# Masked attention: the routed experts' rows are scaled on ScalarE and summed on TensorE

### Which function is being tuned?

```python
selected = jnp.einsum('ted,te->td', expert_out, gates)     # two experts a row
x = (shared + selected)
...
q, k, v = x_normed @ Wq, context @ Wk, context @ Wv         # 16 heads of 8
scores = jnp.einsum('bhid,bhjd->bhij', q, k) * scale
scores = jnp.where(context_mask[:, None, None, :], scores, max_neg)
out = jnp.einsum('bhij,bhjd->bhid', jax.nn.softmax(scores, axis=-1), v)
x = x + out.reshape(B, N, DIM) @ Wo
```

### What does the change do?

ScalarE multiplies the two gathered row blocks of a batch by their gates in place (`scale_rows`). TensorE adds them up in PSUM by two matmuls with the identity (`merge`), for batches 0 to 4 in bank 7 and for the others in the free columns of bank 2. VectorE adds that sum to `X` with one instruction. One batch is combined in a step, and norm groups are of two batches from the third batch on. `banks_free` waits for more, and small copies of VectorE go. The lines of TensorE's, ScalarE's and VectorE's programs:

```diff
@@ TensorE: banks_free(b)
                     pe.wait_ge(n_z, 2 * (B + min(b, NB)))
                     if b > 3:
                         pe.wait_ge(L.x_out, b - 3)
+                    if L.mask:
+                        pe.wait_ge(combined, COMBINE0[1] + 2 * min(b + 4, NB))
@@ TensorE: weigh(b, 0) of the first batch
-                        elif L.n == 2:
+                        elif L.mask:
+                            pe.wait_ge(combined, COMBINE0[1] + 2 * 5)
+                        else:
                             pe.wait_ge(shared_done, 4 * (SH1.groups0 + 4))
@@ TensorE
+                def merge(b, out_of):
+                    if L.mask and b < NB:
+                        pe.wait_ge(n_scaled, b + 1)
+                        if b > 0:
+                            pe.wait_ge(combined, COMBINE0[1] + 2 * b)
+                        for k in range(2):
+                            last = mm(out_of, ident[:, :], got3[2 * b + k], start=(k == 0), stop=(k == 1))
+                        last.then_inc(n_merged, 1)
...
+                for b in range(2):
+                    merge(b, bank[7][:, 0:P])
                 for b in range(2):
                     turn_x(b)
                     query(b)
                 scores(0)
+                for b in range(2, 5):
+                    merge(b, bank[7][:, 0:P])
                 for t in range(NB + 2):
...
                     banks_free(t + 1)
                     if t >= 2:
                         project(t - 2)
+                    merge(t + 5, bank[2][:, 3 * P:4 * P])
                     if t + 1 < NB:
                         scores(t + 1)
@@ ScalarE
+                def scale_rows(b):
+                    if L.mask and b < NB:
+                        for k in range(2):
+                            n = 2 * b + k
+                            act.wait_ge(gathered3[n % 16], 16 * (n // 16 + 1))
+                            last = a(got3[n], got3[n], ACT.Copy, scale=rc[f"gate{k + 1}"][:, b:b + 1])
+                        last.then_inc(n_scaled, 1)
+
                 act.preload_act_table(ACT.Exp)
+                for b in range(2):
+                    scale_rows(b)
                 turned_x(0)
                 query(0)
                 turned_x(1)
+                for b in range(2, 6):
+                    scale_rows(b)
                 for t in range(NB + 2):
...
                     if t + 2 < NB:
                         turned_x(t + 2)
+                    scale_rows(t + 6)
@@ VectorE: combine(b)
-                    for k in range(2):
-                        j = 2 * b + k
-                        dve.wait_ge(gathered3[j % 16], 16 * (j // 16 + 1))
-                        xb = X[:, b * D:(b + 1) * D]
-                        stt(xb, got3[j], rc[f"gate{k + 1}"][:, b:b + 1], xb, ALU.mult, ALU.add).then_inc(combined, 1)
-                        dve.wait_ge(combined, COMBINE0[R.n] + 2 * b + k + 1)
-                    v.tensor_copy(carry[:, :], g_mv[:, 0, 0:1])
+                    dve.wait_ge(n_merged, b + 1)
+                    xb = X[:, b * D:(b + 1) * D]
+                    out_of = bank[7][:, 0:P] if b < 5 else bank[2][:, 3 * P:4 * P]
+                    tt(xb, xb, out_of, ALU.add).then_inc(combined, 2)
+                    dve.wait_ge(combined, COMBINE0[R.n] + 2 * b + 2)
@@ VectorE: what follows normalise in step t
-                    todo = {0: tiles(2, 3) + [(norm_group, (2, 2, n_xn))], 1: tiles(4, 5) + [(norm_group, (4, 2, n_xn))],
-                            2: tiles(6, 7), 3: [(norm_group, (6, 2, n_xn))] + tiles(8), 4: tiles(9, 10, 11),
-                            5: [(norm_group, (8, 4, n_xn))], 6: tiles(12, 13), 7: tiles(14), 8: tiles(15),
-                            9: [(norm_group, (12, 4, n_xn))]}
+                    todo = {0: tiles(2, 3) + [(norm_group, (2, 2, n_xn))] + tiles(4)}
+                    for t in range(1, NB - 4):
+                        todo[t] = tiles(t + 4) + ([(norm_group, (t + 3, 2, n_xn))] if t % 2 else [])
```

More of the change, by code:

```diff
@@ L359, in build @@
         n_q_psum, n_q = sem("n_q_psum"), sem("n_q")
+        n_scaled, n_merged = sem("n_scaled"), sem("n_merged")
         n_s, n_z, n_p = sem("n_s"), sem("n_z"), sem("n_p")
```

### What does the profiler show before the change?

One profiled execution on the slowest core, in us unless ns is written; L12 is line 12 of the kernel. 1 busy time (PEld: TensorE's weight loads), 2 busy tenths in 40 slices (PEclk: granted clock), 3 DMA queues, 4 the chain that ended last, 5 costly groups with the idle time before them and its releaser, 6 DMA issues.

```text
span 1196.0 us, 16800 instructions
## 1 busy us (share of the span) xinstructions
PE 925.4 (77%) x5201; PEld 662.1 (55%) x5202; DVE 643.4 (54%) x1783; ACT 457.9 (38%) x992; POOL 368.4 (31%) x441
## 2 busy tenths in 40 slices
PE   4989997899995767677879973859985688967870
PEld 4546665654583645554467863536664567754440
DVE  1337878520015999985577761303334788664341
ACT  4655553376632332232236642413322344531220
POOL 5013333154024545433012310451114533105125
PEclk8999999899996779887889996779998698978895
DMA  7724452106653222220000002511111100001112
GB/s 206 233 78 169 143 168 65 36 36 228 239 154 90 56 78 77 73 78 1 1 1 1 2 7 85 191 51 47 46 48 37 35 14 10 1 1 39 46 46 72
DMA packets 90268, 89.38 MB, mean 75 GB/s; under 512 B 10167, under 2 KB 77499, under 8 KB 87739
## 3 DMA queue, kind: packets, MB, share of 16 engines
q1 hardware_dynamic: 76675, 45.94, 13.4%
q0 software_dynamic: 9104, 21.25, 5.5%
q10 hardware_dynamic: 4424, 21.34, 4.7%
HBM read 50.01 MB, written 37.22 MB: 73 GB/s over the span
## 4 chain that ended last, share of the span: by engine, by line
PE 52%; DVE 23%; issue 6%; POOL 6%; ACT 5%; DMA 4%; ACTq 2%; SPq 1%; POOLq 0%; DVEq 0%
PE psum L900 6%; PE psum L1168 5%; PE psum L887 5%; PE psum L1029 5%; POOL rows L764 4%; PE psum L1185 4%; DVE rs L1840 4%; PE psum L1016 3%; PE psum L950 3%; DVE RA L1834 3%; PE psum L916 2%; DVE X L1857 2%; PE psum L1311 2%; PE psum L1176 2%; ACTq L1688 2%
## 5 line engine op out<-in xcount | busy, mean ns | idle before, releaser
L695 POOL TENSOR_TENSOR RA<-RA,rs_w 128x616 f32<-128x616 f32 x64 | 99.3, 1553 | 227.8 <-DVE rs_w L1841 227.8
L1385 ACT ACTIVATE RH<-psum 128x384 f32<-128x384 f32 (+6 forms) x236 | 103.3, 477 | 95.0 <-PE psum L1016 42.4
L916 PE MATMUL psum<-R,xnT 128*128 128x308 f32 x256 | 95.0, 515 | 33.3 <-DVE RA L1834 30.8
L764 POOL DMA_INDIRECT rows<-XN,to_row x80 | 77.0, 962 | 127.1 <-DVE texp L2007 103.6
L2069 DVE COPY RH<-psum 128x512 f32<-128x512 f32 (+1 forms) x62 | 37.0, 596 | 107.4 <-PE psum L1176 105.1
L916 PEld LDWEIGHTS psum<-R,xnT 128*128 128x128 f32 x256 | 55.6, 230 | 63.1 <-issue 52.3
L1840 DVE TENSOR_REDUCE rs<-RA 128x8 f32<-128x616 f32 x64 | 75.6, 1182 | 25.4 <-ACT RA L1446 25.3
L887 PE MATMUL psum<-RH,CT 97*128 97x512 f32 (+1 forms) x160 | 78.0, 614 | 8.5 <-ACT RH L1385 6.0
L1029 PE MATMUL psum<-RH,R 128*72 128x128 f32 x640 | 83.4, 281 | 0.0
L791 POOL DMA_DIRECT2D outs<-row_out x62 | 33.6, 541 | 147.0 <-DVE row_out L2076 147.0
L1385 ACT ACTIVATE R<-psum 128x385 f32<-128x385 f32 (+2 forms) x114 | 59.6, 528 | 49.0 <-issue 19.7
(11 more groups left out here) (274 smaller groups left out, 1854.3 us busy)
## 6 DMA issues: line engine op xcount, KB each, us to landing
RP<-u SPq DMA_DIRECT2D x32, 576.0 KB, 4.2
u<-RV ACTq DMA_DIRECT2D x10, 1024.0 KB, 4.2
u<-RM ACTq DMA_DIRECT2D x8, 1024.0 KB, 4.0
RW<-in_L_ffn_w_dram SPq DMA_DIRECT2D x16, 256.0 KB, 2.9
R<-in_L_ffn_experts_w_dram SPq DMA_DIRECT2D x16, 256.0 KB, 3.3
outs<-row_out POOLq DMA_DIRECT2D x62, 64.0 KB, 1.8
rows<-zero_tile POOLq DMA_DIRECT2D x1, 2560.0 KB, 19.5
R<-in_L_ffn_Wl_ND2H_dram SPq DMA_DIRECT2D x1, 2048.0 KB, 11.1
```

Source lines behind the costliest of these rows:

```text
L695: g.tensor_tensor(z, z, spread(rs, 2, NK), ALU.mult).then_inc(pn_ready, 1)
L764: g.indirect_dma_start(R.rows[:, :], bass.IndirectOffsetOnAxis(ap=to_row[k][:, t:t + 1], axis=0), XN[:, t * D:(t + 1) * D], None).then_inc ...
L916: last = mm(bank[u][:, 0:QW], xnT[b % 2][:, :], T_all[:, b * KW + u * QW:b * KW + (u + 1) * QW], start=True, stop=True)
L1385: return a(o, i, ACT.Copy)
```

### What were the times without the change?

| what | value |
|---|---|
| runs, us | 1195.8, 1199.95, 1200.5 |
| profiled execution, us | 1197.61 |
| span of the profile, us | 1196.0 |
| busy over the span: PE, DVE, ACT, POOL | 925.4, 643.4, 457.9, 368.4 us |
| 970 to 980 us: PE, DVE busy | 6.68, 9.55 us of 10 |
| 1030 to 1040 us: PE, DVE busy | 10.00, 6.53 us of 10 |
| granted clock, 920 to 940 us and 1030 to 1040 us | 0.50 and 1.00 |

### What was expected?

VectorE was taken to bound masked attention up to scores(12), TensorE late in it, with VectorE's order deciding. Scores(0) to scores(12) summed to 101 us instead of 96.0, 5 us slower: 1205 us, between 1193 and 1215.

### Did it help?

New time over old: 1.0063, so slower.

Seven runs took 1202.15 to 1208.86 us, median 1206.89 us; seven of the kernel before 1193.37 to 1201.98 us, median 1200.27 us. The ratio is 1.0063, with a 95% interval of 1.0037 to 1.0090. The profiled execution took 1206.0 us.

The account below looks back on a forecast made before the run.

Parts of the forecast that it names:

- VectorE saves about 8 us and gives back about 6 us to smaller norm groups: Masked attention: one addition and fewer copies save VectorE 0.5 us a batch, 8 us; two more norm groups return 6 us.
- Scores(t+1) is held until combine(t+4), behind add_y and normalise, and this decides: Masked attention: scores(t+1), formerly waiting 3.2 us for two softmax halves, now also waits for combine(t+4), 4.7 us.
- A step without a norm group takes 6.0 us, one with it 9.1 us, 7.5 us on average: Steps 3 to 11 of masked attention: closed loop of about 6.0 us, with a norm group 9.1 us, average 7.5 us.
- little: Masked attention: unsized small addition to the 101 us, for TensorE at the lower clock in its new gaps.
- Step 0 holds scores(1) back by about 4 us: Step 0 of masked attention: scores(1) waits behind norm group 2 and combine(4), about 4 us.
- 101 us from scores(0) to scores(12) where 96.0 stood: Masked attention, scores(0) to scores(12): summed to 101 us against 96.0 us before, last steps unchanged.
- The other side: Steps 1 to 11: TensorE stays fed, 6.6 us a step, stage 10 us shorter, 1190 us; faster by over 0.5%: 0.2.

### Why was the prediction right, and where it was not?

The forecast was 1205 us, 5 us slower, for the reason that most of VectorE's saving would be given back and the order of its work would decide; measured were 1206.89 us where the kernel before took 1200.27 us, 6.6 us slower.

The main cause of the measured outcome: the change puts `combine` (the addition of a batch's expert rows to `X`) of one batch into every step of VectorE's program, behind `normalise` (the division by the softmax's sums), which itself waits for TensorE, and ahead of the norm group and the next softmax, which TensorE waits for. So the two engines take turns in a loop of two steps, 17.0 us long, where two steps of the kernel before took 15.7 us on average (steps 1 to 11). With `combine` moved ahead of `normalise`, in step 0 also ahead of the norm group, and nothing else changed, the kernel took 1196.17 us where the kernel before took 1196.21 us: the loss is gone. In the profiled executions the stage, from first gather to last addition, took 150.3 to 152.7 us in the three kernels with one batch a step and `combine` late, and 136.5 to 142.3 us in the kernel before and the four others.

- *VectorE saves about 8 us and gives back about 6 us to smaller norm groups.* As work both sizes were off: the addition took 0.28 us for two times 0.35 us as foreseen, but VectorE's busy time fell by 6.1 us net and not by 2. Splitting the groups of four in the kernel before raised it by 3.6 us (643.4 to 647.0 us), and from there to the changed kernel, with the same groups, it fell by 9.7 us. As cost the 6 us did not come: the kernel before with its groups of four split into groups of two took 1195.94 us against 1200.7 us, no loss (ratio 0.9984, 0.9954 to 1.0014). Busy time was not the measure here; where it stands in the loop was.
- *Scores(t+1) is held until combine(t+4), behind add_y and normalise, and this decides.* Half right. The place of `combine` decides; the loss does not need the wait. In the changed kernel TensorE did stand idle for `combine`, 9.7 us in nine projections and 5.7 us in four merges. But the kernel before with only the new list of steps, and no added wait, was as slow as the changed kernel (1206.77 us against 1196.21 us), and the wait on top of it added 1.0 us by the medians, 2.9 us by the ratios, less than the intervals can tell apart. With `combine` moved ahead in the kernel with only the new list, it took 1194.69 us against 1200.7 us. The forecast named the path from `normalise` through `combine` to the scores, and left out the path from `normalise` through `combine` and the norm group to the next softmax, which exists without the wait.
- *A step without a norm group takes 6.0 us, one with it 9.1 us, 7.5 us on average.* Too short, above all without a group: from softmax to softmax such steps took 6.9 to 7.4 us, those with a group 9.4 to 9.7 us (8.6 us in the last), two in a loop 17.0 us, and steps 1 to 11 8.4 us each. (For steps 3 to 11, five of them with a group, the two kinds give 7.7 us on average; 7.5 us is their plain mean.) The "little" that the forecast allowed for the lower clock is the mis-sized term: in a loop of the changed kernel from 964 to 981 us the scores of a batch took 1.00 us behind their mask, the next transposes 1.47 us and the first part of the weighing 1.25 us, and 0.52, 0.81 and 0.87 us in a late step at full clock. That is 1.5 us of the 1.9 us by which the loop exceeded 15.1 us.
- *Step 0 holds scores(1) back by about 4 us.* From softmax(0) to softmax(1) it was 4.5 us, 12.8 us where 8.3 stood; scores(1) themselves began 12.7 us after scores(0) where 5.95 stood, but in the kernel before they had lain ready for 2.4 us until VectorE came to them. Putting combine(4) ahead of the norm group brought 2.2 us of it back in the trace.
- *101 us from scores(0) to scores(12) where 96.0 stood.* It was 105.1 us. The stage grew by 11.7 us in the profiled execution, more than the 6.6 us by which the runs moved; the profile of before entered the stage 5.2 us later, which other executions of the same code did not. The total came out near its forecast although the sum for the stage was too small by 4 us, so its closeness is in part luck.
- *The other side: even spreading keeps TensorE fed, steps come down to VectorE's own 6.6 us, 1190 us.* In the changed kernel VectorE was busy for 5.9 us a step in steps 1 to 11, but the steps took 8.4 us. The gain came in part, but in another kernel: one batch a step on VectorE with `combine` placed early took 1194.69 us against 1200.7 us, 0.3% faster (ratio 0.9937 to 0.9997), and moving the work to other engines was not needed for it.

The wait itself has a reason that no run here tested, since none left it out: the sums of batches 5 and later lie in bank 2, whose other columns the scores use. The Trainium skill, "PSUM — Partial Sum Buffer", section "PSUM bank collisions raise a hardware error", asks to guard PSUM by bank (more exactly, by bank and quadrant of partitions) and not by address. Besides, all sums from batch 5 on share one place in bank 2: `merge` carries the same wait and stands ahead of the scores in TensorE's program, so without the wait in `banks_free` it would still hold the scores back.

### What carries over to other kernels?

Here 6.1 us of work taken off an engine that waits for another one gained nothing. Rather than its busy time, find the loop in which the two wait for each other, and count what lies on it between being released and releasing. Within an in-order engine, work whose inputs are ready (here `combine`) belongs ahead of work that waits for the other engine (`normalise`), not behind it; that move was worth 13 us by ratio in one kernel, and with its counterpart in step 0 the whole loss in the other. A chain of waits names one path that held the work up, and a second one may lie close behind it: the experiment with the new list and no added wait was as slow, so the wait on the chain was not needed for the loss.

### What did the runs show of the hardware?

The granted clock could make a gap on TensorE cost more than its own length. With the changed list of steps put alone into the kernel before, TensorE was busy for 1.64 us of a stretch of 4.10 us, and the clock was 0.50 for the 4.1 us behind it. TensorE's busy time in steps 1 to 11 was 83.7 us at a mean clock of 0.81 there, and with `combine` moved ahead 72.1 us at 0.93, for the same matmuls. Not every gap ended so: in the changed kernel with `combine` moved ahead TensorE was busy for 1.92 us of a stretch of 3.30 us, and the clock stayed at 1.00 there and in the 2.6 us behind it.

A scaling of 128x128 by a gate on ScalarE took 0.41 us, more than the 0.35 us of VectorE's scale-and-add that it replaces. From step 1 on it is off the path; ahead of softmax(0), where scaling and merging follow the gather, the start became 1.2 us longer.
